# Summing the experts and making both norms in one stage, sequence by sequence

### What is the reference?

```python
x = L0_attn_hidden_states
xn = _layernorm(x, axis=-1)
s = _L0_attn_ref(xn, ...)
g = _silu(_L0_ffn_ref(xn, ...))       # y = sum over 2 experts of w_e * out_e, + xn
x = x + s * g
xn = _layernorm(x, axis=-1)           # the first norm (eps 1e-5)
s = _L1_attn_ref(xn, ...)             # begins with _ln(xn): the second norm (eps 1e-5)
g = _silu(_L1_ffn_ref(xn, ...))       # scores = (_ln(xn) * ln_g + ln_b) @ centroids.T, for all tokens
x = x + s * g
```

### Which lines change?

`Sums` and `Norms1` become one stage, `Between`, that stands where the sums stood, ahead of the fence and of the loads of layer 1's weights. In round b DVE sums sequence b, applies both norms to sequence b-1, finishes sequence b and takes its statistics, and keeps the scores of sequence b-2. Both norms are taken from one mean and variance: POOL makes both factors with two additions and one power on 2 x 4 columns, and DVE writes xn1 and n_tok from x with two operations per block. ACT writes both `xhat_chan` and the version with gain and offset. `m_ln_g`, `m_ln_b` and `centroids` are loaded at the beginning of the mixture, the other 27 loads stay where they were. Statistics, factors, n_tok and n_chan have two sets of buffers; the layer's tail gets buffers of its own. The core of the difference:

```diff
+class Between:
...
+        apply = sum([[f"x{c}", f"n{c}"] for c in range(CH)], [])
+        self.dve = C.steps("y_vectors", rounds=[
+            ([f"a{c}" for c in range(CH)] + [f"b{c}" for c in range(CH)] if b < NB else []) + (apply if 0 < b <= NB else [])
+            + (["mul", "out"] + sum([[f"s{c}", f"v{c}"] for c in range(CH)], []) if b < NB else []) + (["sc"] if b >= 2 else [])
+            for b in range(NB + 2)])
...
+def between_pool(C, R, Y, answered):
...
+    gathers(0)
+    gathers(1)
+    for b in range(NB):
+        var, v = Y.var[b % 2], Y.mv[b % 2][:, :, 1]
+        pool.wait_ge(*Y.dve.at(b, f"v{CH - 1}"))
+        if b >= 2:
+            pool.wait_ge(*Y.dve.at(b - 1, f"n{CH - 1}"))
+        pool.tensor_scalar(var[:, 0, :], v, LN_EPS, None, ALU.add).then_inc(Y.pool.give(b, "v0"), 1)
+        pool.tensor_scalar(var[:, 1, :], v, 1.0 + LN_EPS, LN_EPS * LN_EPS, ALU.mult, ALU.add).then_inc(Y.pool.give(b, "v1"), 1)
+        pool.wait_ge(*Y.pool.at(b, "v1"))
+        pool.tensor_tensor(Y.rstd[b % 2][:, :, :], var[:, :, :], w["minus_half"][:, :].unsqueeze(1).to_broadcast([P, 2, CH]),
+                           ALU.pow).then_inc(Y.pool.give(b, "rs"), 1)
+        if b + 2 < NB:
+            gathers(b + 2)
...
+def between_pe(C, Y, loaded):
...
+            pe.wait_ge(*Y.dve.at(b + 1, f"n{CH - 1}"))
+            if b >= 2:
+                pe.wait_ge(*Y.dve.at(b, "sc"))
+            for c in range(CH):
+                t = pe.transpose(C.bank[6 + b % 2][:, c * P:(c + 1) * P], Y.n_tok[b % 2][:, c, :], w["ident"][:, :])
...
+def between_dve(C, R, L, Y):
...
+        if 0 < b <= NB:
+            n = (b - 1) % 2
+            dve.wait_ge(*Y.pool.at(b - 1, "rs"))
...
+                dve.tensor_scalar(L.xn1[:, t, :], C.x_tok[:, t, :], Y.mv[n][:, c, 0:1], Y.rstd[n][:, 0, c:c + 1],
+                                  ALU.subtract, ALU.mult).then_inc(Y.dve.give(b, f"x{c}"), 1)
+                dve.tensor_scalar(Y.n_tok[n][:, c, :], C.x_tok[:, t, :], Y.mv[n][:, c, 0:1], Y.rstd[n][:, 1, c:c + 1],
+                                  ALU.subtract, ALU.mult).then_inc(Y.dve.give(b, f"n{c}"), 1)
...
+    fence(C, Y.dve.at(NB + 1, "sc"), Y.act.at(NB, "nc"))
...
-    norms1_pe(C, R, N)
-    norms1_act(C, R, N)
-    norms1_dve(C, R, N)
-    norms1_pool(C, N)
-    normed = N.dve.at(NB - 1, "sc")
-    nc.tensor.wait_ge(*normed)
-    nc.scalar.wait_ge(*normed)
-    nc.vector.wait_ge(*normed)
```

More of the change, by code:

```diff
@@ L1944, in tiles_pool @@
                         weights(X, i + 1, X.down_w, t_down, X.down_in)
[L1947 to L1956, removed]
@@ L1966, in sums_pool @@
                 t = b * CH + c
[L1967 to L1977, removed]
@@ new lines, in between_act @@
+def between_act(C, L, Y, loaded):
+    act, w = C.nc.scalar, C.w
+    act.wait_ge(*loaded)
+    for b in range(NB + 1):
+        if b < NB:
+            act.wait_ge(*Y.dve.at(b, f"b{CH - 1}"))
+            act.activation(Y.acc[b % 2][:, :, :], Y.acc[b % 2][:, :, :], ACT.Silu).then_inc(Y.act.give(b, "silu"), 1)
+        if b:
+            bank = C.bank[6 + (b - 1) % 2]
+            act.wait_ge(*Y.pe.at(b - 1, "tr"))
+            act.activation(L.xhat_chan[:, (b - 1) * S:b * S], bank[:, :], ACT.Copy).then_inc(Y.act.give(b, "xh"), 1)
+            if b >= 3:
+                act.wait_ge(*Y.pe.at(b - 2, "ct"))
+            act.activation(Y.n_chan[(b - 1) % 2], bank[:, :], ACT.Identity, scale=w["m_ln_g"][:, 0:1],
+                           bias=w["m_ln_b"][:, 0:1]).then_inc(Y.act.give(b, "nc"), 1)
@@ L1981, in sums_dve @@
+def between_dve(C, R, L, Y):
     dve = C.nc.vector
-    for r, b in enumerate(range(Y.n, NB, 2)):
+    for b in range(NB + 2):
         blocks = slice(b * CH, (b + 1) * CH)
[L1984 to L2000, removed]
@@ L2003, in layer0_mixture @@
-def layer0_mixture(C, R, x_in, tables, routed, answered, xn_dram):
+        if b < NB:
+            rows, acc = Y.rows[b % 2], Y.acc[b % 2]
+            dve.wait_ge(Y.got[b % 2].sem, 16 * 2 * CH * (b // 2 + 1))
+            if b >= 2:
+                dve.wait_ge(*Y.dve.at(b - 2, "out"))
+            for c in range(CH):
+                t = b * CH + c
+                dve.scalar_tensor_tensor(out=acc[:, c, :], in0=rows[:, c, :], scalar=R.weight[:, 0, t:t + 1], in1=Y.xn[:, t, :],
+                                         op0=ALU.mult, op1=ALU.add).then_inc(Y.dve.give(b, f"a{c}"), 1)
+            for c in range(CH):
+                t = b * CH + c
+                dve.wait_ge(*Y.dve.at(b, f"a{c}"))
+                dve.scalar_tensor_tensor(out=acc[:, c, :], in0=rows[:, CH + c, :], scalar=R.weight[:, 1, t:t + 1], in1=acc[:, c, :],
+                                         op0=ALU.mult, op1=ALU.add).then_inc(Y.dve.give(b, f"b{c}"), 1)
@@ new lines, in between_dve @@
+        if b < NB:
+            stats, mv = Y.stats[b % 2], Y.mv[b % 2]
+            dve.wait_ge(*Y.act.at(b, "silu"))
+            dve.tensor_tensor(acc, acc, C.s0[:, blocks, :], ALU.mult).then_inc(Y.dve.give(b, "mul"), 1)
+            dve.wait_ge(*Y.dve.at(b, "mul"))
+            dve.tensor_tensor(C.x_tok[:, blocks, :], C.x_tok[:, blocks, :], acc, ALU.add).then_inc(Y.dve.give(b, "out"), 1)
+            dve.wait_ge(*Y.dve.at(b, "out"))
+            for c in range(CH):
+                t = b * CH + c
+                dve.bn_stats(stats[:, c, :], C.x_tok[:, t, :]).then_inc(Y.dve.give(b, f"s{c}"), 1)
+                dve.wait_ge(*Y.dve.at(b, f"s{c}"))
+                dve.bn_aggr(mv[:, c, :], stats[:, c, :]).then_inc(Y.dve.give(b, f"v{c}"), 1)
@@ L2008, in layer0_mixture @@
     nc.scalar.dma_start(xn[:, :, :], xn_dram.rearrange("b (c p) h -> p (b c) h", p=P)).then_inc(*xn_in.up())
-    Y = [Sums(C, n, X[n], xn) for n in range(2)]
+    Y = Between(C, X, xn)
+    norm_w = C.loads("norm_weights")
+    load_weights(C, ins, norm_w, [("m_ln_g", [P, 1]), ("m_ln_b", [P, 1]), ("centroids", [P, E])])
     tiles_pe(C, X)
@@ L2018, in layer0_mixture @@
         nc.vector.wait_ge(*loads.now())
[L2019 to L2022, removed]
+    between_pool(C, R, Y, answered)
+    between_act(C, L, Y, norm_w.now())
+    between_pe(C, Y, norm_w.now())
+    between_dve(C, R, L, Y)
+    fence(C, Y.dve.at(NB + 1, "sc"), Y.act.at(NB, "nc"))
 LN4 = sum([[f"s{c}", f"a{c}"] for c in range(CH)], [])
@@ L2106, in norms1_pe @@
[L2106 to L2119, removed]
@@ L2122, in norms1_act @@
[L2122 to L2134, removed]
@@ L2137, in norms1_dve @@
[L2137 to L2158, removed]
```

73 lines of the change are left out of this document (48 added, 25 removed).

### Where does the old version spend its time?

One profiled execution on the slowest core, in us unless ns is written; L12 is line 12 of the kernel. 1 busy time (PEld: TensorE's weight loads), 2 busy tenths in 40 slices (PEclk: granted clock), 3 DMA queues, 4 the chain that ended last, 5 costly groups with the idle time before them and its releaser, 6 DMA issues.

```text
span 4806.3 us, 133303 instructions
## 1 busy us (share of the span) xinstructions
PE 3832.1 (80%) x60442; PEld 2942.7 (61%) x60442; DVE 2650.3 (55%) x4474; ACT 1807.7 (38%) x2917; POOL 1183.0 (25%) x1156
## 2 busy tenths in 40 slices
PE   5888888888888888888989999505777777787775
PEld 4777868777787777777868888402333333333334
DVE  5354454543535445354335555436886797787663
ACT  2323333333333433333346666302344434434432
POOL 2231312313123131231345555331000000000333
PEclk9899999998999999999989999756888888888887
DMA  6341000001000000000054444111121121122243
GB/s 201 114 147 36 24 21 12 21 25 26 12 12 18 9 16 11 9 18 7 14 175 156 150 160 149 59 31 28 45 71 36 49 58 49 39 55 58 46 57 110
DMA packets 201396, 280.52 MB, mean 58 GB/s; under 512 B 86712, under 2 KB 144320, under 8 KB 194688
## 3 DMA queue, kind: packets, MB, share of 16 engines
q1 hardware_dynamic: 131040, 107.05, 9.2%
q0 software_dynamic: 24016, 107.80, 6.8%
q10 hardware_dynamic: 45776, 57.15, 3.5%
HBM read 213.49 MB, written 70.51 MB: 59 GB/s over the span
## 4 chain that ended last, share of the span: by engine, by line
PE 22%; DVE 15%; issue 6%; POOL 3%; ACT 3%; DMA 2%; another core or an unknown queue 1%; SPq 0%; DVEq 0%; POOLq 0%; ACTq 0%
PE psum L1783 5%; DVE ss_h L2740 4%; PE psum L1790 3%; DVE ss_h L2729 2%; DVE at_mx L2459 2%; PE psum L2616 2%; PE psum L1810 1%; PE psum L1796 1%; PE psum L1774 1%; POOL e_h L1967 1%; DVE ss_h L2744 1%; DMA ss_rows<-bc_scratch 1%; PE psum L2332 1%; PE psum L2335 1%; DVE ss_xc L2708 1%
## 5 line engine op out<-in xcount | busy, mean ns | idle before, releaser
L869 DVE TENSOR_TENSOR sd_z<-psum,sd_z 128x512 f32<-128x512 f32 x320 | 219.2, 689 | 408.8 <-PE psum L737 408.8
L2483 POOL TENSOR_TENSOR at_qs<-at_q,slot_of 128x512 f32<-128x512 f32 x32 | 43.6, 1362 | 1033.1 <-ACT at_q L2368 626.1
L2616 PE MATMUL psum<-ss_h,ident 128*128 128x512 f32 x512 | 279.8, 673 | 20.8 <-DVE ss_h L2744 15.5
L2740 DVE TENSOR_TENSOR_SCAN ss_h<-ss_da,ss_h 128x1024 f32<-128x1024 f32 x128 | 293.2, 2290 | 0.7
L916 POOL TENSOR_TENSOR sd_z<-id,s_up 128x512 f32<-128x512 f32 x64 | 81.3, 1271 | 839.0 <-DVE s_up L875 838.5
L1783 PE MATMUL psum<-e_h,e_mid_w 128*128 128x256 f32 x1248 | 284.4, 381 | 0.9 <-ACT e_h L1827 0.9
L1783 PEld LDWEIGHTS psum<-e_h,e_mid_w 128*128 128x128 f32 x1248 | 238.5, 191 | 34.5 <-ACT e_h L1827 1.6
L737 PE MATMUL psum<-sd_z,s_do 64*64 64x64 f32 x6144 | 223.3, 227 | 27.6 <-ACT s_do L818 26.8
L737 PE MATMUL psum<-s_low,s_up 64*64 64x64 f32 x6144 | 223.2, 224 | 26.5 <-DVE sd_z L869 22.3
L737 PEld LDWEIGHTS psum<-sd_z,s_do 64*64 64x64 f32 x6144 | 205.3, 142 | 60.7 <-issue 31.8
L2407 ACT ACTIVATE at_pt<-psum 128x512 f32<-128x512 f32 x320 | 165.2, 603 | 186.9 <-PE psum L2335 186.8
(11 more groups left out here) (476 smaller groups left out, 9833.9 us busy)
## 6 DMA issues: line engine op xcount, KB each, us to landing
ss_rows<-bc_scratch SPq DMA_DIRECT2D x128, 512.0 KB
answered<-ce_zeros ACTq DMA_DIRECT2D x19, 1024.0 KB, 5.3
routed<-ce_zeros ACTq DMA_DIRECT2D x16, 1024.0 KB, 9.5
st_eg<-gate_scratch SPq DMA_DIRECT2D x128, 128.0 KB, 5.3
table_mid<-in_t_mid ACTq DMA_DIRECT2D x4, 1536.0 KB, 7.7
m_w<-in_m_w ACTq DMA_DIRECT2D x16, 256.0 KB, 8.2
table_down<-in_t_down ACTq DMA_DIRECT2D x1, 2560.0 KB, 11.8
g_x<-in_x SPq DMA_DIRECT2D x8, 256.0 KB, 6.0
```

Of the source, the lines that this page charges most:

```text
L869: dve.tensor_tensor(d.z[:, :, :], bank[:, :].rearrange("p (a t) -> p a t", a=NP), d.z[:, :, :], ALU.add).then_inc(T.dve.give(r, name), 1)
L2616: t = pe.matmul((b5, b6)[m][:, :], w["ident"][:, :], Z.h_of(b, n)[:, m, :], start=False, stop=(n == DS - 1), skip_group_check=True)
L2740: dve.tensor_tensor_scan(flat, flat2(Z.da[n % 2][:, :, :]), flat, 0.0, ALU.mult, ALU.add).then_inc(sig(f"s{n}"), 1)
```

### How long did it take before?

| | |
|---|---|
| median of 3 runs | 4787.41 us (4783.35 to 4797.1) |
| profiled execution, its time / its span | 4808.13 us / 4806.3 us |
| the sums, from the first gather | 3084.2 to 3174.2 us |
| the loads of layer 1's weights and their preparation | 3174.2 to 3196.4 us |
| the norms | 3196.5 to 3298.9 us |
| layer 1 | from 3298.9 us |

### What was predicted before the run?

POOL's gather queue bounds the sums, latency between engines the norms. Norms removed 102.4, longer merged stage -27.8, loads +1.4, POOL's late beginning -8.9: 67.1 us less, 4720.3 us, range 4703 to 4740.

### What happened to the run time?

Faster: a run takes 1.6% less time than it did.

The changed kernel took 4710.73 us (median of 4 runs, 4698.89 to 4719.67) against 4786.1 before: 75.4 us less, a ratio of 0.9837 with a 95% interval of 0.981 to 0.9864. Two further series (again, again2) gave 0.9868 (0.9848 to 0.9889) and 0.9863 (0.9846 to 0.9881), or 65.2 and 67.6 us less. The prediction was 67.1 us less, 4720 in 4703 to 4740.

What follows compares the result with a forecast made beforehand.

Steps and rivals of the forecast that it cites:

- Removal and merging: Norms' stage: its 102.4 us go, 27.8 are given back by the longer merged stage; layer 1 begins 76.0 us earlier.
- POOL's period: Merged stage, per sequence: gathers 10.17, factors 2.55, slowing beside DVE 0.25, so POOL sets the pace at 13.0 us.
- The ring: Merged stage: POOL's factors find DVE's statistics ready, 9.3 us of landing and work against 13.0, margin some 3 us.
- The uncovered end: End of the merged stage: after the last gathers the last sequence runs down a chain nothing covers, to scores at 3202.0.
- The loads: Weight loads before layer 1: three of 30 issues move to the mixture's beginning on SP's queue, 1.4 us less.
- POOL's late chain: Start of layer 1: POOL's 19.3 us setup, formerly begun behind the norms, now begins with layer 1; 8.9 us lost.
- The sum: Whole kernel: 102.4 - 27.8 + 1.4 - 8.9 = 67.1 us less, median from 4787.4 to 4720.3.
- Absorbed: Rival, start of layer 1: DVE or the scan hides POOL's late beginning, 8.9 us don't show, 4711; chance 0.16.
- Held gathers: Rival, merged stage: each gather loses 0.34 us to a DVE norm operation, 16 us in all, 4736; chance 0.14.
- Closed ring: Rival, merged stage: POOL's factors wait for DVE before the next gathers, period 22.2, 60 us lost, 4780; chance 0.03.
- Held DVE: Rival, merged stage: DVE's operations wait for gathers to end, 25.2 us a sequence, 85 us lost, 4805; chance 0.03.

Runs made afterwards that it cites:

- again: The changed kernel once more, unaltered, against the kernel before: 4721.95 against 4787.14 us, ratio 0.9868.
- again2: The changed kernel a third time, unaltered, against the kernel before: 4725.48 against 4793.05 us, ratio 0.9863.
- ring: Changed kernel, but POOL issues a sequence's gathers just ahead of that sequence's factors, not two sequences on: 4776.8 us, 54.9 above the changed kernel.
- early_pool: Changed kernel, but POOL waits for weights and preparation only ahead of the first at_qs, not its layer 1 memsets: 4709.01 us, 12.9 below the changed kernel.

### Why was the prediction right, step by step?

- **Removal and merging.** Layer 1 was to begin 76.0 us earlier; B is 76.8 us shorter than in the first trace of before, and again's 75.3 shorter than in its second.
- **POOL's period.** 13.0 forecast, 13.0 measured. The exact agreement is luck, as two errors cancel: the power is 1.67 us, not 1.85 (between the bounds 1.04 and 2.08), and gathers average 1.031 instead of 0.971, 0.48 us a sequence and not 0.25. The first behind the factors takes 1.14 to 1.24 (1.09 in ring, where DVE is idle beside it), and one more of each sequence is held for 0.5.
- **The ring.** No wait of POOL ahead of the factors except at the last sequence, as argued; run ring puts the price of the other order at 55 to 60 us, where the rival said 60.
- **The uncovered end.** 19.6 us forecast from the last gather's end to the last scores, 18.0 measured (3175.2 to 3193.2).
- **The loads.** 1.1 us less, not 1.4: 21.1 us from the last scores to the end of the preparation, against 22.2 before.
- **POOL's late chain.** This is the term that was too small: 8.9 forecast, 8.0 measured up to at_qs, but 10.5 up to the second at_x, and early_pool gives 10.6 back. Of the 2.5 us in between, 1.75 lie in PE's work right behind at_qs. From PE's first matmul on at_qs to the first of L2335 (now L2349) it is 7.83 us before and 9.58 now:

```profile
3310.41 1.17 PE L2308 MATMUL psum<-at_k,at_qs 32*128 32x128 f32 x32 [2.87 <-POOL at_qs L2483]
...
3318.24 1.04 PE L2335 MATMUL psum<-at_qs,at_k 32*128 32x512 f32 x8
```

```profile
3233.92 2.09 PE L2322 MATMUL psum<-at_k,at_qs 32*128 32x128 f32 x32 [3.92 <-POOL at_qs L2497]
...
3243.50 1.04 PE L2349 MATMUL psum<-at_qs,at_k 32*128 32x512 f32 x8
```

  The same 32 matmuls took 2.09 us instead of 1.17. Over the 17 us behind at_qs PE's granted clock was 0.82 in the changed kernel, as shown above, and 0.99 before; ahead of at_qs PE was busy for 6.64 of 18.42 us, and before for 7.70 of 10.45:

```profile
3298.88:3309.33 10.45, 7.70 (x17) 4.03 (x17) 7.11 (x33) 4.66 (x6) 0.38 (x2) 0.67 0.01 2
3309.33:3326.50 17.17, 14.16 (x120) 6.16 (x120) 8.23 (x11) 8.46 (x14) 3.51 (x3) 0.99 0.02 5
```

  So PE worked closer to the lower of its two levels, behind a longer time with little to do. That the idle time alone brought the clock down was not tested: in early_pool, where at_qs follows at_x sooner than in the kernel before (8.54 us), the clock behind it was 0.90 and the same stretch of PE took 8.90. C holds other variation too: in ring, with 0.81 behind at_qs and 9.57 for the same stretch, it was 159.5.
- **The sum.** B came out 0.8 us better than forecast and C 1.6 worse, which makes 66.4 us from the first gather to the second at_x, against 67.1. That the total fits so closely is partly luck.
- **The rivals.** Absorbed: refuted by early_pool. Held gathers, 0.34 each: the mean rose by 0.06. Closed ring: ring shows that period, 21.2 us, and the changed kernel shows 13.03. Held DVE: norm operations average 0.345 and 0.378, not 1 us. The Trainium skill, "GPSIMD Engine Reference", section "2.1 Instruction dispatch", has about 6 us for the first call after a change of configuration; the changed kernel shows two, 5.77 and 6.77, and early_pool hides the first by issuing it early.

### What carries over to other kernels?

Two stages, one bound by a queue and one by latency, merge to little more than the queue's time, if the queue's owner has a whole unit of independent work between what it starts and what it needs from it; the order of that one queue was worth 55 of 65 us here. Look at what ran unseen beside a stage that is removed: POOL's setup chain cost 10 us as soon as its cover was gone, and a weaker wait brought it back. Cut traces at a few events before comparing spans, since the variation elsewhere was larger (20 us in E) than most terms.
